# Reordering the pair stage, idle products through both routings, and a fixed expert for tile 0, in a kernel of two transformer layers with experts

### What does this kernel compute?

```python
h = L0_tok(x)                                  # patches along a Hilbert curve, three levels, fused
h = h + L0_attn(layernorm(h))                  # spiking: q, k, v and the output are 0 or 1
h = h + L0_ffn(layernorm(h))                   # top 1 of 8 experts
h = h + L1_attn(layernorm(h))                  # linear attention with decay, gate, layernorm
h = h + L1_ffn(layernorm(h))                   # top 2 of 8 experts

# L0_ffn                                       # L1_ffn
probs = softmax(xt @ Ws + bs)                  # probs = softmax(flat @ router_w.T)
routes = argmax(probs)                         # topk_probs, topk_idx = top_k(probs, 2)
h = gelu(xt @ W1[e] + b1[e])                   # running = 1 + 0.1 * (probs.sum(0) - 1) + 0.01
y = h @ W2[e] + b2[e]                          # w = topk_probs / running[topk_idx]; w /= w.sum(-1)
out = y[routes] * probs.max(-1)                # out = sum of w * expert(silu) over the two
```

### Which lines change?

Pairs: the four products are issued one behind the other into four banks, the second spike tile is written by VectorE straight from PSUM, and the transposes use other banks. Routing: idle bf16 products stand before, between and behind the rank and map products; layer 0's one-hot is written narrow at once; the one-hot rows are made ahead of the tile map. Every expert's count is taken as at least one, so that tile 0 is always expert 0's and its first weight is loaded ahead of the map. In the expert stage the transpose of tile 1 stands inside tile 0's product. In layer 1 the f32 idle products are bf16 ones, VectorE makes the first norm into the attention and the last one out of it, and the work on the routing weights is split around tile 0.

```diff
@@ -63,6 +63,7 @@
 D2 = D // 3
 REGION = 7488
+Y3_BANKS = (1, 0, 7, 6)
 Z_BANKS = (7, 2, 3, 6)
 PARTS = [(0, (0, 1)), (0, (2, 3)), (1, (0, 1, 2, 3))]
...
@@ -509,7 +512,17 @@
             for k in range(2):
                 m = ffn[k]
+                def first_weights():
+                    sp.dma_start(w1buf[:, 0, 0:3 * (F0, F1)[k] // 2], a[("w1a", "w1b")[k]][0:P, :]).then_inc(m["w0"], 16)
+                if k == 0:
+                    sp.wait_ge(pe_t, 5)
+                    first_weights()
                 for t in (PAIRS, range(T))[k]:
+                    if k == 1 and t == T - 1:
+                        sp.wait_ge(pv_done, T)
+                        first_weights()
                     if k == 1:
                         sp.wait_ge(xn_last, t + 1)
                     elif t < HALF:
@@ -528,9 +541,9 @@
                     sp.dma_start(w1buf[:, b, 0:3 * F // 2], a[("w1a", "w1b")[k]][bass.ds(e * P, P), :]
                                  ).then_inc(m[f"w{b}"], 16)
-                weights(0, 0, None)
+                weights(1, 1, None)
                 sp.wait_ge(m["rows0"], 16)
-                for s in range(1, WB):
+                for s in range(2, WB):
                     weights(s, s, None)
                 with sp.Fori(0, (n - WB) // WB) as i:
...
@@ -612,7 +625,7 @@
                 pool.wait_ge(var_ready[1], b + 1)
                 nc.gpsimd.tensor_tensor(both(rstd[:, 1, :], b), both(var_eps[:, 1, :], b), mhalf[:, 0:2], ALU.pow
                                         ).then_inc(rstd_ready[1], 1)
...
@@ -622,15 +635,22 @@
             def norm_in(t):
                 root(2, t, 1, t + 1)
-                pool.wait_ge(rstd_ready[2], t + 1)
-                nc.gpsimd.tensor_scalar(xn[:, t, :], H[:, t, :], mv[:, 2, t, 0:1], rstd[:, 2, t:t + 1],
-                                        ALU.subtract, ALU.mult).then_inc(xn_ready, 1)
+                if t >= 1:
+                    pool.wait_ge(rstd_ready[2], t + 1)
+                    pool.wait_ge(xn_ready, T + HALF + t)
+                    nc.gpsimd.tensor_scalar(xn[:, t, :], H[:, t, :], mv[:, 2, t, 0:1], rstd[:, 2, t:t + 1],
+                                            ALU.subtract, ALU.mult).then_inc(xn_ready, 1)
+            def residual(t):
                 pool.wait_ge(xn_ready, T + HALF + t + 1)
                 nc.gpsimd.tensor_tensor(H[:, t, :], H[:, t, :], lnw[:, 1, :], ALU.add).then_inc(res_ready, 1)
             def norm_out(t):
...
@@ -698,12 +723,6 @@
             for b in range(IMAGES):
                 last = tr(bank(2, DH, P, b * P), pg1.rearrange("p (f b) -> p b f", b=IMAGES)[:, b], ident)
             last.then_inc(pe_t, 1)
-            def keep_warm(n, bk):
-                for _ in range(n):
-                    mm(bank(bk), ident, cst[:, 0:512])
             def level0_transposed(part, bk):
...
@@ -855,26 +874,30 @@
             def y3(b):
-                pe.wait_ge(s_ready, b + 1)
+                if b == 1:
+                    pe.wait_ge(s_second, 1)
+                else:
+                    pe.wait_ge(s_ready, b + 1 if b == 0 else b)
                 if b >= 2:
-                    pe.wait_ge(fire_done, b - 1)
+                    pe.wait_ge(xt_ready, T)
                 for h in range(2):
                     for part in range(3):
                         for c in range(2):
                             r = DH + 1 - c
-                            last = mm(bank(7 - b % 2, P, D, h * D), s16[0:r, b % 2, h, c, :], w3s[0:r, part, c, :],
+                            last = mm(bank(Y3_BANKS[b], P, D, h * D), s16[0:r, b % 2, h, c, :], w3s[0:r, part, c, :],
                                       part == 0 and c == 0, part == 2 and c == 1)
                 last.then_inc(y3_done, 1)
             def pair_transposed(b):
+                pe.wait_ge(s_ready, HALF - 1)
                 pe.wait_ge(xn_ready, T + b + 1)
                 pe.wait_ge(xn_second, b + 1)
                 if b >= 2:
                     pe.wait_ge(pair_copied, b - 1)
                 for h in range(2):
                     for c in range(2):
-                        last = tr(bank(b % 2, DH, P, (2 * h + c) * P), xn[:, b + h * HALF, c * DH:(c + 1) * DH], ident)
+                        last = tr(bank(4 + b % 2, DH, P, (2 * h + c) * P), xn[:, b + h * HALF, c * DH:(c + 1) * DH], ident)
                 last.then_inc(pe_xt, 1)
             def pair_logits(b):
@@ -885,31 +908,32 @@
                 return last
             pe.wait_ge(rw_in, 64)
+            pe.wait_ge(bnw_ready, 3)
             pe.wait_ge(kv_ready, HALF)
-            pe.wait_ge(bnw_ready, 3)
+            xa(2)
             y3(0)
-            xa(2)
             pe.wait_ge(qT_ready, T)
+            xa(3)
             y3(1)
-            xa(3)
-            filler(4, 3)
+            y3(2)
+            y3(3)
             pair_transposed(0)
-            y3(2)
-            filler(3, 3)
+            filler(2, 3)
             pair_transposed(1)
             pair_logits(0)
-            y3(3)
-            filler(2, 3)
+            filler(4, 3)
+            pair_logits(1)
             pair_transposed(2)
-            pair_logits(1)
-            filler(2, 3)
+            filler(3, 3)
             pair_logits(2)
             pair_transposed(3)
+            filler(2, 3)
             pair_logits(3).then_inc(logit_done, 1)
             def route(k):
+                filler((4, 10)[k], 7)
                 pe.wait_ge(oh_ready, k + 1)
                 for s in range(T):
...
@@ -918,6 +942,7 @@
                 for t in range(T):
                     last = mm(bank(4, P, E), ones16[:], oh16[:, t * E:(t + 1) * E], t == 0, t == T - 1)
                 last.then_inc(rank_done, 1)
+                filler(16, 7)
                 n = T * (k + 1)
                 nt = (NT0, NT1)[k]
                 for i in range(n):
@@ -925,9 +950,13 @@
                         pe.wait_ge(ohr_ready, (2 * k) + i // 4 + 1)
                     last = mm(bank(6, P, 3 * nt), ohr[:, i, :], AB[:, i, :, 0:nt], i == 0, i == n - 1)
                 last.then_inc(inv_done, 1)
-                if k == 1:
+                if k == 0:
+                    filler(18, 7)
+                else:
+                    filler(8, 7)
                     pe.wait_ge(imp_ready, 1)
                     mm(bank(5, P, E), ones[:], rt[:, 0, 0, :]).then_inc(imp_done, 1)
+                    filler(6, 7)
             def mlp(k):
                 m = ffn[k]
@@ -947,13 +976,16 @@
                                       cst[half, C_ID + h * D2:C_ID + (h + 1) * D2])
                     last.then_inc(m["xt"], 1)
-                def up(s, b, quarter, prior, following=None):
+                def up(s, b, quarter, prior, following=None, inserted=None):
                     pe.wait_ge(m["xgT"], s + 1)
                     pe.wait_ge(m[f"w{b}"], (quarter + 1) * 16)
                     if prior:
                         pe.wait_ge(m["act"], s - 1)
                     for f in range(C // 2):
+                        if inserted and f == 1:
+                            rows(*inserted)
+                            xt(inserted[0])
                         for c in range(3):
                             for h in range(2):
...
@@ -975,14 +1007,15 @@
                                       w2s[half, b % 2, c * D:(c + 1) * D], c == 0, c == C - 1)
                     last.then_inc(m["down"], 1)
-                keep_warm(2, 3)
                 pe.wait_ge(texp_ready, k + 1)
                 rows(0, 0)
                 xt(0)
-                up(0, 0, 0, False, (1, 0))
-                xt(1)
+                filler(4, 7)
                 pe.wait_ge(map_ready, 2 * k + 2)
+                if k == 1:
+                    pe.wait_ge(imp_read, 1)
+                up(0, 0, 0, False, None, (1, 0))
                 for s in range(1, XB):
                     up(s, s, 0, s >= 2, ((s + 1) % XB, (s + 1) // XB))
                     xt((s + 1) % XB)
@@ -1114,11 +1147,7 @@
                 mm(bank(OUT_BANK, P, D, 2 * P), og[:, t % 2, 0:P], wo[:, 0, :], True, False)
                 mm(bank(OUT_BANK, P, D, 2 * P), og[0:DB, t % 2, P:2 * P], wo[0:DB, 1, :], False, True).then_inc(wo_done, 1)
-            keep_warm(10, SC_BANK)
-            pe.wait_ge(back[0][0], 16)
-            keep_warm(2, SC_BANK)
-            pe.wait_ge(var_ready[2], 1)
-            keep_warm(1, SC_BANK)
+            filler(33, SC_BANK)
             transposed(0)
             project_qk(0)
             pe.wait_ge(wg_ready, 1)
@@ -1141,10 +1170,13 @@
                 values(t)
                 if t + 1 < HALF:
                     state(t + 1)
+            pe.wait_ge(pt_ready, 2 * T)
             out_projected(T - 1)
             transposed(T + 2)
+            filler(2, SC_BANK + 3)
             pe.wait_ge(attn_out, T)
             logits(T - 2)
+            filler(6, SC_BANK + 3)
             transposed(T + 3)
             logits(T - 1).then_inc(logit_done, 1)
             route(1)
@@ -1251,22 +1283,21 @@
             def spikes_out(b):
```

(94 more changed lines are left out.)

### What did one profiled run look like?

How to read it: one execution, slowest core, us unless ns; L and a number is a source line. 1 busy time by engine, 2 the same in 40 slices (tenths; PEclk the granted TensorE clock), 3 DMA queues, 4 the chain that set the end, 5 groups by cost and what they waited for, 6 DMA issues and landing times.

```text
span 358.0 us, 8734 instructions
## 1 busy us (share of the span) xinstructions
PE 300.9 (84%) x3188; PEld 246.4 (69%) x3188; DVE 186.1 (52%) x565; ACT 134.4 (38%) x295; POOL 141.4 (40%) x163
## 2 busy tenths in 40 slices
PE   8899999766469999998989999997227999999920
PEld 4774567555169999996478887864114999999910
DVE  7962554542723443342327877653484555555516
ACT  4032222613537677674023322230221444445500
POOL 4770010240273445222433655632115566665320
PEclk9999999995589999999999999995557999999985
DMA  7727992011277556400300000000016676777127
GB/s 193 122 93 272 407 363 48 1 55 35 76 241 242 184 178 188 163 24 25 99 3 0 13 13 11 13 25 11 11 44 196 189 216 206 202 189 189 64 70 226
DMA packets 22566, 43.83 MB, mean 122 GB/s; under 512 B 5012, under 2 KB 13384, under 8 KB 22536
## 3 DMA queue, kind: packets, MB, share of 16 engines
q1 hardware_dynamic: 15352, 33.22, 30.1%
q0 software_dynamic: 4256, 7.92, 7.9%
q10 hardware_dynamic: 2928, 2.29, 2.0%
HBM read 37.32 MB, written 6.10 MB: 121 GB/s over the span
## 4 chain that ended last, share of the span: by engine, by line
PE 74%; DVE 11%; DMA 6%; issue 3%; POOL 3%; ACT 1%; ACTq 0%; DVEq 0%; POOLq 0%
PE ps L662 70%; PE ps L665 4%; POOL w_space L562 2%; DMA w2a<-y_rows 2%; DMA w_space<-in_x,idx 1%; DVE ohr L1708 1%; DMA xg<-xn_rows,gid 1%; DMA idx<-in_idx 1%; DVE stats L1604 1%; DMA y_rows<-ys,did 1%; DVE H L1600 1%; ACTq L1410 0%; DVE xn L1543 0%; DVE w_space L1852 0%; POOL rstd L572 0%
## 5 line engine op out<-in xcount | busy, mean ns | idle before, releaser
L662 PE MATMUL ps<-xgT,w_space 64*128 64x128 f32 x1092 | 70.9, 279 | 4.7 <-DVE xgT L1778 2.4
L662 PEld LDWEIGHTS ps<-xgT,w_space 64*128 64x128 f32 x1092 | 66.3, 191 | 7.9 <-issue 3.5
L662 PE MATMUL ps<-w_space,hT 64*128 64x192 f32 x728 | 68.1, 328 | 2.7 <-DVE ys L1793 2.6
L662 PEld LDWEIGHTS ps<-w_space,hT 64*128 64x128 f32 x728 | 59.1, 188 | 3.3 <-issue 3.3
L604 POOL DMA_INDIRECT y_rows<-ys,did x38 | 37.4, 983 | 59.0 <-DVE ys L1793 58.7
L596 POOL DMA_INDIRECT xg<-xn_rows,gid x38 | 36.9, 972 | 47.0 <-DVE did L1728 30.7
L572 POOL TENSOR_TENSOR rstd<-var_eps,mhalf 128x1 f32<-128x1 f32 (+1 forms) x28 | 16.6, 594 | 54.1 <-DVE var_eps L1538 54.1
L1776 DVE COPY xgT<-ps 128x256 f32<-128x256 f32 x38 | 16.1, 425 | 35.2 <-PE ps L665 35.1
L1294 ACT ACTIVATE hT<-ps,b1a 128x128 f32<-128x128 f32 x90 | 24.9, 378 | 11.4 <-PE ps L662 11.4
L1307 ACT ACTIVATE w_space<-w2b 128x768 f32 x23 | 19.4, 844 | 25.4 <-PE ps L662 19.5
L662 PE MATMUL ps<-region 32*128 32x256 f32 (+4 forms) x208 | 22.3, 324 | 2.0 <-DVE ys L1872 0.7
(11 more groups left out here) (205 smaller groups left out, 469.7 us busy)
## 6 DMA issues: line engine op xcount, KB each, us to landing
w_space<-in_w1b SPq DMA_DIRECT2D x23, 384.0 KB, 3.9
w_space<-in_w1a SPq DMA_DIRECT2D x15, 576.0 KB, 3.9
w2a<-in_w2a SPq DMA_DIRECT2D x8, 576.0 KB, 8.0
w2b<-in_w2b SPq DMA_DIRECT2D x8, 384.0 KB, 12.8
xn_rows<-xn SPq DMA_DIRECT2D x16, 96.0 KB, 1.6
region<-bn_rows ACTq DMA_DIRECT2D x2, 384.0 KB
b2a<-in_b2a SPq DMA_DIRECT2D x1, 768.0 KB, 15.8
w2a<-y_rows SPq DMA_DIRECT2D x4, 192.0 KB, 4.6
```

The costliest lines, as they stand in the source:

```text
L662: return nc.tensor.matmul(o, l, r, start=start, stop=stop)
```

### What were the times without the change?

| | |
|---|---|
| median of 3 runs | 359.19 us (357.28 to 362.13) |
| profiled execution: its time, its span | 359.86 us, 358.0 us |
| busy: TensorE, VectorE, ScalarE, GpSimd | 84%, 52%, 38%, 40% |
| chain that ended last: TensorE, VectorE, DMA | 74%, 11%, 6% |
| pairs: first comparison starts, last logits end | 67.45 us, 86.56 us |
| first routing: logits ready, tile 0's product starts | 86.56 us, 100.76 us |
| 36 products up of one tile: tile 0, tile 2 | 3.57 us, 2.21 us |
| attention of layer 1: first transpose | 179.86 us |
| second routing: logits ready, tile 0's product starts | 254.35 us, 273.71 us |

### Did it help?

Run time went down by 4.0%.

The changed kernel takes 345.36 us (345.10 to 346.85), the kernel before 360.16 us (357.28 to 362.13): a ratio of 0.960, 95% interval 0.953 to 0.968. That is 14.8 us less where 15.2 were forecast. The profiled execution has a span of 345.0 us, 13.0 less than before; it is the slowest of the four (346.85 us), so the trace shows less than the medians do. Executions more than 1.5% above the fastest of their kernel are left out of ratios and intervals.

A forecast was written before the change was run, and what follows sets the result against it. Where the change acts, TensorE was taken to wait for short VectorE and GpSimd chains or work at half clock. Terms 5.5 + 0.7 + 2 + 3 + 4.5, given as about 15.5 of 359.2 us, led to 344 us, range 338 to 352.

The forecast's parts named there:

- Pairs: Pair stage: with all four products first, VectorE's chain ends near 77 and the logits near 81, 5.5 us gained.
- First routing by ordering: First routing: the direct narrow one-hot and the one-hot rows ahead of the tile map give about 0.7 us.
- Not the weights but the gather ends tile 0's wait: First expert stage: the gather of rows, not the weight load, still ends the wait; no size of its own.
- First tile at full clock: First expert stage: if idle products hold the clock, tile 0's 3.57 us becomes 2.2; 2 us in the sum.
- Start of attention: Ahead of layer 1's attention: 33 bf16 products replace 26 f32 ones and end near 176, 3 us gained.
- Second routing: Last attention tile to second expert stage: norm, ordering, no f32 products, inserted transpose and some clock give 4.5 us.
- ordering and the missing f32 products: Second routing: ordering gives 0.5 us, and no f32 products in front of tile 0 gives 1.4 us.
- The inserted transpose: Second expert stage: tile 1's transpose placed inside tile 0's product gives 1.2 us.
- 0.6 for the norm: End of layer 1's attention: making the last norm on VectorE gives 0.6 us, counted in the second routing's 4.5.
- the 0.8 for the clock: Second routing's term: some clock won back gives 0.8 us, though part stays slow after the last attention tile.
- The strongest way to slower: Both routings: clock falls despite idle products, which hold each up by about 6 us; about 367 us; slower: 0.05.
- The five terms of the forecast: Whole kernel: pairs 5.5, first routing 0.7, first tile 2, start of attention 3, second routing 4.5; given as about 15.5 us.

### Why was the prediction right, and where steps of it missed?

The main cause of the measured 14.8 us is the order of TensorE's work in the pair stage, the largest single part but not all of it. With that stage alone changed, the kernel before fell to 0.980 of its time (interval 0.972 to 0.988), about 7 us, and with only the order put back the changed kernel rose from 345.4 to 355.3 us. In the trace the stage gives 5.9 of the profiled 13.0 us; the other gains there are 2.9 us from the shorter list of idle products ahead of attention, 2.0 in the second routing, and 2.3 in the first tiles of the two expert stages.

- **Pairs, forecast 5.5 us: right.** The prediction read a wait of 2.56 us in front of the fourth comparison as the sign that its product stood too far back in TensorE's queue. With the four products in front, no comparison behind the first waits for its product, the fourth starts at 72.67 us and not at 77.45, and the routing begins at 80.41 (forecast: near 81) and not at 86.59. The Trainium skill, page "Trainium Architecture — The Big Picture", section "Inside one NeuronCore", says that each engine has its own instruction stream and that engines meet only through semaphores; the trace agrees, as with the old order put back the input of the fourth product was written by 69.26 us, the product began at 75.97, and the comparison was back at 77.46. In these two profiles the order also kept the clock: with the old one put back the granted clock was 0.67 between 75 and 80 us, in the changed kernel 1.00, and the way from the fourth comparison to the routing took 10.99 us and not 7.74.
- **First routing by ordering, forecast 0.7 us: right in size, but the time to tile 0's product did not fall (14.25 us, before 14.17).** Without any idle products the way from the first operation of the routing to the reading of the map took 7.08 us where it took 7.82 before, 0.7 less. In the changed kernel's profile it took 7.38, as the clock fell. The gather of tile 0's rows behind it then took 4.00 us where it took 3.53, by the chain of waits, and the prediction had no term for that. It took 4.00 to 4.31 us in all six profiles with the new routing, also without idle products (4.07) and with tile 0's weight loaded behind the map (4.00), and 3.63 with the pair stage alone changed. So neither the idle products nor the early weight lengthened it. The next weight was issued 1.76 us ahead of the gather before (93.81 and 95.57) and 0.40 us after (88.55 and 88.95); that the two transfers now share the DMA engines for longer is argued from these times, and was not tried.
- **Not the weights but the gather ends tile 0's wait: right.** With the weight loaded behind the map again tile 0's product began as long after its transpose as with the early load, 1.57 us in the first expert stage and 1.66 in the second.
- **First tile at full clock, forecast 2.0 us: 1.6 where the clock held.** Its 36 products and the rest of the way to the product down took 5.56 us, not 7.14; without the idle products they took 7.65, at half clock. As forecast, ScalarE's table load, 1.28 us, then stands on the path, and leaves a wait of 0.99 us. But the condition, that the idle products hold the clock, was met in three of five profiles. With the weight loaded late and with the f32 list put back, the same idle products in the routing stood in front, the clock fell within half a microsecond of the start of tile 0's product, and the way took 7.20 us in both.
- **Start of attention, forecast 3 us: right, and in part given back.** The shorter list of idle products brings the first transpose 2.9 us forward: with the f32 list put back it came again 11.26 us after the list began, and not 8.32. But in the profiled execution the clock then fell to 1.2 GHz for 3.4 us, and the first 24 products took 4.79 us; with 39 idle products ahead of attention in place of 33, and the clock up, they took 3.14. The prediction did not have that, and the attention took 75.24 us and not 74.53 although its last norm is faster.
- **Second routing, forecast 4.5 us: the mis-sized term, 2.0 by the trace.** For the attention, for the routing up to tile 0's product, and for tile 0 the gains are -0.7, 2.0 and 0.7 us. The routing gave what ordering and the missing f32 products were put at, 1.9. The inserted transpose was put at 1.2 and gave 0.7: tile 1's rows are copied out only by 263.68 us, and its product waits 0.40 us for them. The attention was to give 0.6 for the norm and part of the 0.8 for the clock. Its fall at the start cost 1.65 us. The norm took 0.38 us on VectorE and 1.01 on GpSimd, the 0.6 forecast, but six idle products at half clock stood in front of the last transpose, which began 0.46 us behind the norm where it began 0.15 us behind it before. How much of the rest is the clock cannot be told from one execution: the attention as it was before took 74.53 us in one profile and 72.17 in another, with only the pair stage changed.
- **The strongest way to slower, that the clock falls despite the idle products and they hold up the routings, did happen in part, and cost little.** The clock fell in the first routing at 82.1 us, after a pause of 0.73 us and just ahead of the sixteen idle products, which took 5.12 us. But it was back at 85.5, within them, and the map came only 0.3 us later than without any idle products. The 367 us put on this way do not follow from the prediction's figures: two delays of 6 us are less than the 12.9 us of its gains that need no clock (5.5 + 0.7 + 3.0 + 3.7). The Trainium skill, page "TensorE: Matmul & The Clock Gate", section "Wait — 56ns, not 53.3ns?", puts products of 512 columns 426.7 ns apart at 1.2 GHz and 215.7 ns at 2.4 GHz; the trace agrees, with 0.43 us between weight loads at half clock and 7.30 us for 33 products (221 ns each) at full clock, within 3%.

So by the trace the stages of the table add up to 12.6 us, and the whole span is 13.0 shorter. The five terms of the forecast, as they are listed, add up to 15.7 us and not 15.5. The medians differ by more than the profiles, 14.8 us, as the profile of the changed kernel is of its slowest execution, 346.85 us. That the forecast of 344 us lies so close to 345.36 is in part luck, with two terms that gave 3.3 us less than they were put at and a kernel before that ranged from 357.3 to 362.1 us.

### What carries over to other kernels?

Where an engine waits for a product that was ready to run, look at what stands in front of it in the producer's queue: moving independent products ahead was the largest single gain here, 5.9 of 13.0 us in the trace. Idle products can pay where a chain of other engines is followed by a burst of matmuls (2.7 us here by the medians, 3.6 by the stages of one profile each), but they did not hold the clock in every execution. Make the list end with the chain, since a list of f32 products that ran past it cost 2.9 us. Before loading something earlier, check in the trace that it is what lands last.

### What did the runs show of the hardware that was not expected?

- The same list of instructions in a stage kept the clock in one execution and lost it in another. After a pause of TensorE of about one microsecond in front of attention, the granted clock fell to 0.50 in two profiles (pauses of 1.02 and 1.07 us) and stayed at 1.00 in two (0.96 and 0.99 us). The attention behind it took 75.24 and 75.19 us where it fell, 72.10 and 72.43 where it held. In front of the first expert stage, after a pause of 1.71 us for the gather, the clock fell in one profile and held in another. The Trainium skill says on the page "TensorE: Matmul & The Clock Gate", section "What's actually happening", that the number of products until the clock rises is "run-variable"; in the runs here the fall varied too.
- So a comparison of two spans of single executions can be off by some three microseconds on this kernel (with 39 idle products ahead of attention, executions of one kernel took 342.34 to 345.83 us), and stages had to be compared by their own landmarks.
